# A Gauss-Jordan step that updates one more row and drops a negated copy, in a group-norm and whitening kernel

### Which function is being tuned?

```python
x = x + whiten(group_norm(x, 32 groups), weight, bias)   # x: (32, 128, 56, 56) f32
# whiten, per group of 8 channels:
cov = einsum('gim,gjm->gij', xg, xg) / M + 1e-4 * eye    # xg: centred channels, M = N*H*W
e, v = eigh(cov)
proj = einsum('gik,gk,gjk->gij', v, rsqrt(e), v)         # inverse square root of cov
out = proj @ xg * weight + bias
```

### Which lines change?

A step gave seven rows of the window their update, and wrote the eighth, the pivot's row negated, by an instruction of its own. Now minus ones are set below the matrix's diagonal ahead of time, and the product and the update take eight rows, 64 elements in place of 56. The eighth row comes out as the pivot's row divided by minus the pivot, so the last scaling needs the weights alone. Group 1's root product goes from behind job 11 to behind job 9.

```diff
-PIVOT_STEPS = 4
+PIVOT_STEPS = 3
...
-    stat 1 root 0 mu 1 shift 0 cov 1 job 0 1 2 mupp 1 job 3 4 5 6 7 8 9 10 11 root 1 job 12 13 14 shift 1
+    stat 1 root 0 mu 1 shift 0 cov 1 job 0 1 2 mupp 1 job 3 4 5 6 7 8 9 root 1 job 10 11 12 13 14 shift 1
...
-        outer = sb("outer", [P, GROUPS, CG - 1, CG])
+        outer = sb("outer", [P, GROUPS, CG, CG])
...
+                    flat = gj[:, g].rearrange("p r c -> p (r c)")
+                    pool.memset(flat[:, 2 * CG * CG::2 * CG + 1][:, 0:CG], -1.0).then_inc(cleared, 1)
...
-                dve.tensor_tensor(outer[:, g], w[:, s + 1:s + CG, s:s + 1].broadcast_to([P, CG - 1, CG]),
-                                  w[:, s:s + 1, s + 1:s + 1 + CG].broadcast_to([P, CG - 1, CG]),
-                                  ALU.mult).then_inc(chain[g], 1)
-                dve.tensor_scalar(w[:, s + CG, s + 1:s + 1 + CG], w[:, s, s + 1:s + 1 + CG], -1.0, None,
+                dve.tensor_tensor(outer[:, g], w[:, s + 1:s + 1 + CG, s:s + 1].broadcast_to([P, CG, CG]),
+                                  w[:, s:s + 1, s + 1:s + 1 + CG].broadcast_to([P, CG, CG]),
                                   ALU.mult).then_inc(chain[g], 1)
 
             def update(g, s):
                 dve.wait_ge(chain[g], AFTER[f"outer_{s}"])
-                rest = gj[:, g, s + 1:s + CG, s + 1:s + 1 + CG]
+                rest = gj[:, g, s + 1:s + 1 + CG, s + 1:s + 1 + CG]
...
-                dve.scalar_tensor_tensor(out=inv[:, g], in0=gj[:, g, CG:, CG:], scalar=k_("weights"),
-                                         in1=rinv[:, g].unsqueeze(2).broadcast_to([P, CG, CG]), op0=ALU.mult,
-                                         op1=ALU.mult).then_inc(chain[g], 1)
+                dve.tensor_scalar(inv[:, g], gj[:, g, CG:, CG:], k_("weights"), None, ALU.mult).then_inc(chain[g], 1)
```

More of the change, by code:

```diff
@@ L145 @@
          "devmu", "rec", "first_b", "quot", "second_a", "heron", "second_b", "rate", "rated", "spread_a", "spread_b", "devrate",
-         "mu", "mm", "init", "less", *(f"{what}_{s}" for s in range(GJ) for what in ("recip", "outer", "negated", "update")), "rows",
+         "mu", "mm", "init", "less", *(f"{what}_{s}" for s in range(GJ) for what in ("recip", "outer", "update")), "rows",
          "pick", "sum", "base", "amat_a", "amat_b"]
@@ L503, in init @@
                 dve.wait_ge(cov_joined, g + 1)
-                dve.wait_ge(cleared, 2 + GROUPS)
+                dve.wait_ge(cleared, 2 + 2 * GROUPS)
                 dve.scalar_tensor_tensor(out=gj[:, g, 0:CG, 0:CG], in0=square(k_("eye")), scalar=k_("nodes"),
```

### What did one profiled run look like?

One profiled execution on the slowest core, in us unless ns is written; L12 is line 12 of the kernel. 1 busy time (PEld: TensorE's weight loads), 2 busy tenths in 40 slices (PEclk: granted clock), 3 DMA queues, 4 the chain that ended last, 5 costly groups with the idle time before them and its releaser, 6 DMA issues.

```text
span 68.0 us, 1863 instructions; the slowest of 8 cores (65.1 to 68.0 us)
## 1 busy us (share of the span) xinstructions
PE 52.1 (77%) x627; PEld 37.0 (54%) x627; DVE 27.1 (40%) x145; ACT 17.6 (26%) x40; POOL 2.3 (3%) x13
## 2 busy tenths in 40 slices
PE   0999995699999899999623399999999999910000
PEld 0333983699989398999523294653256547300000
DVE  1000000012000548588886974788532076950000
ACT  2600000000000000025000010789976784930000
POOL 4000008000000000000000000000000000000000
PEclk9999998888888888888887555555555555875555
DMA  0599889999999999999999999982999779999940
GB/s 0 107 286 183 252 276 294 279 308 333 321 301 335 303 361 324 289 332 327 348 317 351 306 369 310 354 330 98 396 345 355 273 303 362 340 356 354 338 141 13
DMA packets 5625, 19.67 MB, mean 289 GB/s; under 512 B 752, under 2 KB 1136, under 8 KB 5616
## 3 DMA queue, kind: packets, MB, share of 16 engines
q1 hardware_dynamic: 5616, 19.56, 87.3%
HBM read 13.13 MB, written 6.42 MB: 288 GB/s over the span
## 4 chain that ended last, share of the span: by engine, by line
PE 53%; DMA 13%; DVE 12%; issue 5%; SPq 3%; DVEq 0%
PE ps_ring L674 44%; DMA t_buf<-xt 13%; PE ps_solve L674 9%; DVE out_buf L561 4%; SPq L335 2%; SPq L324 1%; DVE gj L525 1%; DVE rinv L515 1%; DVE masked L388 1%; SPq L333 1%; DVE moving L410 1%; DVE moving L403 1%; DVE outer L516 1%; DVE masked L384 0%; DVE gj L519 0%
## 5 line engine op out<-in xcount | busy, mean ns | idle before, releaser
L674 PE MATMUL ps_ring<-t_buf 128*64 128x65 f32 (+2 forms) x300 | 21.3, 262 | 1.5 <-DMA t_buf<-xt 1.4
L674 PEld LDWEIGHTS ps_ring<-t_buf 128*64 128x64 f32 (+2 forms) x300 | 19.9, 173 | 3.0 <-issue 2.3
L674 PE MATMUL ps_ring<-x_buf,a_mat 32*32 32x392 f32 x256 | 16.9, 813 | 0.0
L659 ACT ACTIVATE out_buf<-ps_ring,fin_add 128x392 f32<-128x392 f32 x24 | 12.5, 594 | 5.1 <-PE ps_ring L674 5.0
L674 PEld LDWEIGHTS ps_ring<-x_buf,a_mat 32*32 32x32 f32 x256 | 7.5, 132 | 4.8 <-issue 3.9
L384 DVE SCALAR_TENSOR_TENSOR masked<-ps_ring,own_sample 128x128 f32<-128x128 f32 x2 | 0.6, 292 | 19.9 <-PE ps_ring L674 19.9
L636 ACT ACTIVATE root<-v 128x6 f32<-128x6 f32 x2 | 0.4, 208 | 28.1 <-DVE dev L429 28.1
L674 PE MATMUL ps_ring<-filler 128*128 128x512 f16 x15 | 6.1, 582 | 1.6 <-DVE filler L378 1.6
L561 DVE TENSOR_SCALAR out_buf<-ps_ring,fin_add 128x392 f32<-128x392 f32 x8 | 4.9, 625 | 4.0 <-ACT fin_add L652 2.8
L525 DVE SCALAR_TENSOR_TENSOR gj<-outer,rinv,gj 128x56 f32<-128x56 f32 x16 | 4.4, 276 | 0.4
L674 PEld LDWEIGHTS ps_ring<-filler 128*128 128x128 f16 x15 | 1.9, 135 | 4.6 <-issue 4.5
(11 more groups left out here) (60 smaller groups left out, 30.9 us busy)
## 6 DMA issues: line engine op xcount, KB each, us to landing
x_buf<-x SPq DMA_DIRECT2D x8, 784.0 KB, 23.4
out<-out_buf SPq DMA_DIRECT2D x15, 392.0 KB, 3.9
t_buf<-xt SPq DMA_DIRECT2D x11, 520.0 KB, 11.5
t_buf<-xt SPq DMA_DIRECT2D x1, 650.0 KB, 5.3
out<-out_buf SPq DMA_DIRECT2D x2, 196.0 KB, 5.0
cst<-const SPq DMA_DIRECT2D x1, 171.5 KB, 7.9
wb<-scale_bias SPq DMA_DIRECT2D x1, 9.0 KB, 8.0
```

What stands on the lines that cost most here:

```text
L659: act.activation(dst, src, ACT.Identity, bias=bias).then_inc(finished["act"], 1)
L674: return pe.matmul(out_, lhsT, rhs, start=start, stop=stop, skip_group_check=True)
```

### How long did it take before?

| what | before |
|---|---|
| median of three runs | 68.72 us (68.71 to 68.98) |
| profiled execution, slowest core's span | 69.5 us, 68.0 us (core 6) |
| cores' spans | 65.1 to 68.0 us |
| PE, PEld, DVE, ACT busy | 77%, 54%, 40%, 26% |
| TensorE granted clock, 38 to 56 us | 0.50 (the 1.2 GHz level) |
| DMA share at 46:48, 48:50, 50:52 us | 0.39, 1.03, 1.03 |
| DMA share at 52:54, 54:56, 56:58 us | 0.79, 0.81, 1.03 |
| DMA share at 58:60, 60:62, 62:64, 64:66 us | 1.03, 1.02, 1.04, 0.63 |
| TensorE on jobs 3 to 11, ahead of group 1's root | from 43.86, 5.47 us |
| its weight loads of jobs 15 to 18 / next ones | from 51.80 / from 53.12 us |
| ScalarE finishing jobs 2 to 11 | from 45.63, 4.87 us |
| ScalarE finishing job 15 | from 53.52, 0.59 us |
| last VectorE finish seen on the chain | 59.85, 0.62 us |
| stores issued, time to landing | 44.1 to 62.5 us, 4.1 us median |

### What was predicted before the run?

VectorE's serial pivot steps, then the supply of finished jobs to the stores, were taken to bound the kernel. Job 15 loading near 52.65 in place of 51.80 slides stores by 0.85 us: 69.5 us, range 68.7 to 70.1.

### Did it help?

New time over old: 1.0124, so slower.

The changed kernel takes 70.04 us (median of four runs, 69.70 to 70.99) against 68.85 us (68.71 to 69.01) for the kernel before: slower by 1.2%, ratio 1.0124 with a 95% interval of 1.0064 to 1.0184. In some executions, the two profiled ones here among them, some cores show a lower granted clock and the time is longer; the ratios leave these executions out, the medians do not.

A forecast was written before the change was run, and what follows sets the result against it.

The forecast's parts named there:

- The copy is off the path: VectorE's pivot steps: the negated copy fits between the product's end and the waiting update, so removing it saves nothing.
- Wider rows cost 0.02 us a step: Product and update, eight more elements: 0.02 us a step, 0.16 over eight steps; the last scaling gives back perhaps 0.06.
- The inverse comes 0.12 us later: End of group 1's pivot steps on VectorE: inverse ready at about 48.8 us, where it was 48.68 before.
- The root starts 0.35 us sooner: Group 1's root product on TensorE: drained near 48.4 us, waits until about 48.9, starts 0.35 us sooner than 49.27.
- The drain and refill stay, and the fifth job waits 1.3 us for its rows: TensorE around the root: 2.33 us to the next finish stays; fifth job loads 1.3 us behind the first, near 50.8.
- The stores slide by that, because they have no backlog there: Stores from job 15 on: its store comes 0.85 us later, without backlog, and all later stores slide by that.
- The strongest rival, a copy that holds VectorE for 0.09 us a step: Pivot steps: copy holds VectorE, inverse 0.7 us sooner, time 68.4 us; chance of over 0.5% faster 0.10.

### Why was the prediction right?

The main cause: with group 1's root product two jobs sooner, five jobs in place of three stand between it and the shift, and the fifth needs the same rows of TensorE as the first. The root itself starts no sooner, 8.01 us after job 0 against 8.04. With the root's place put back and the new pivot steps kept, the kernel took 68.66 us (68.89 before, 70.04 with the whole change). With the new steps and four jobs behind the root, each on its own rows, it took 69.01 us, ratio 1.0076, and that interval overlaps with the changed kernel's. The DMA engines show the gap: from 10 to 15 us after job 0 the median core's DMA share was 0.83 to 0.88 in the three kernels with three jobs between root and shift (0.83 before), 0.78 and 0.82 in the two with four, and 0.60 to 0.66 in the three with five (0.65 with the change).

- **The copy is off the path: right.** With the negated copy left out and nothing added, a step takes 0.76 us, as before. The update waits for the product, and the copy fitted into that wait.
- **Wider rows cost 0.02 us a step: right.** A step takes 0.78 us, and the last scaling went from 0.28 to 0.25 us (a gain of 0.06 was forecast).
- **The inverse comes 0.12 us later: the term that was mis-sized.** It came 0.41 us later. Eight steps at 0.02 give 0.16 and the scaling gives back 0.03; the rest is a stop of VectorE in the third step that the forecast had no term for, an idle time of 0.49 us where 0.10 is usual, on every core. Before, a smaller one of 0.20 stood ahead of the second step's reciprocal, and that one is gone. With 19 idle instructions put ahead, the stop was gone from the steps and the inverse at 7.48 us after job 0, 0.03 from before.
- **The root starts 0.35 us sooner: wrong by the same stop.** It started no sooner (8.01 us after job 0 against 8.04), so TensorE's wait ahead of it gained nothing. With the old steps in the new order it started at 7.60.
- **The drain and refill stay, and the fifth job waits 1.3 us for its rows: right.** From the root's start to the next finish passed 2.30 us (2.33 before), and the fifth job loaded 1.31 us behind the first. The forecast put job 15's finish 0.85 us later; it came 1.26 later, and with the stop moved away 0.88.
- **The stores slide by that, because they have no backlog there: right in direction, not shown one for one.** The shares from 10 to 15 us after job 0 above, 0.83 and 0.65, leave the DMA engines idle for 0.9 us more, and the median core's span ends 27.6 us after job 0 in place of 26.2. The time went up by 1.19 us by the medians and by 1.2% by the ratio, which is about 0.85 us; 0.8 was forecast. But two kernels whose jobs run alike from job 0 on, with job 15's finish near 13.16, took 69.46 us (old steps, root moved; ratio 1.0035, an interval that holds 1) and 70.14 us (new steps, root moved, 19 instructions put ahead; ratio 1.0162). In the second another stop of 0.36 us stood ahead of job 0 and cost about 0.26 us there, which is a part of the difference; the rest, and with it what the stop in group 1's steps costs of the end time, stays open. That the sum came so near is in part luck: with the old steps and the root moved job 15's finish slid by 0.86 us, as forecast, and that cost 0.57 us by the medians and 0.35% by the ratio; the stop that came on top was not in the sum.

The Trainium skill says in "TensorEngine Tiling (Array Packing)", section Key Properties, that different tiles can load weights and multiply in parallel. The trace agrees: four jobs on different rows load within 0.93 us of the first one's start, and the fifth, back on the first one's rows, loads from 1.31 us.

The strongest rival, a copy that holds VectorE for 0.09 us a step, falls with the kernel that left the copy out: its step takes 0.76 us as before. The chain of waits had booked 0.09 us a step on the copy only because it ran while the update waited.

### What carries over to other kernels?

Before an instruction is removed from a chain, compare the end of what the next one waits for with the next one's start: the product ended at 47.92 us and the update started at 48.02, 0.10 later, as it did without the copy, so the copy was free. When a product that needs the whole array is moved ahead in an order, count the jobs that it leaves behind it and whether they share rows: three or four jobs on rows of their own took about 1.8 and 2.1 us, five took 3.1. And look at where the serial chain ends first, since a product that is issued sooner than its input is ready only turns a drain into a wait. Last, read the whole chain again when instructions are added ahead to move a stop: here one stop left group 1's steps and another came up in group 0's statistics.

### What did the runs show of the hardware?

VectorE's stop keeps to a place in its instruction stream. Counting each wait as an instruction, the change takes out one in each of group 0's eight steps and one in group 1's first, nine ahead of the place where VectorE stopped before (between the first step's update and what follows, 0.20 us idle). Nine instructions further on in the changed kernel is the third step's update, where it stops now. Where the stop falls between a wait and the update, it shows as 0.49 us of idle time; where it falls while an update runs, as 0.20. Leaving the copy out, with the 56-element update kept, put it in the same place (0.47), and 19 more instructions ahead of it took it out of the steps. With these 19 VectorE stopped for 0.35 to 0.37 us ahead of a product of group 0's statistics, on all eight cores, where no other run has a gap.

The Trainium skill says in "Runtime: NRT & Kernel Launch", section Instruction fetch mechanics, that the instruction memory is refilled in blocks of 256 instructions and that the cost of crossing a boundary is mostly hidden. The profile has such traffic (five instruction packets on one queue, 0.08 MB), but no run here shows a fetch at that moment. By the same count the two places, in group 1's third step and with the 19 instructions in group 0's statistics, lie 127 or 128 instructions apart and not 256, so what the stop is stays open; where it stood in the chain, it was 0.39 us over the usual wait and not hidden.
